# Expert tiles ordered by index within the expert, blanked result rows, and the self attention's first items beside the last tiles

### What does this kernel compute?

```python
def _L0_ffn_ref(hidden_states, router_w, w1, b1, w2, b2):      # mixture of experts
    S, B, H, F, E, K = (512, 2, 256, 512, 8, 2)
    ...
    logits = jnp.einsum('th,eh->te', x, router_w)
    topk_logits, topk_idx = jax.lax.top_k(logits, K)
    probs = jax.nn.softmax(topk_logits, axis=-1)
    combine = combine.at[jnp.arange(T)[:, None], topk_idx].add(probs.astype(x.dtype))
    hmid = jnp.einsum('th,efh->etf', x, w1) + b1[:, None, :]
    hmid = jax.nn.gelu(hmid, approximate=False)
    y = jnp.einsum('etf,ehf->eth', hmid, w2) + b2[:, None, :]
    out = jnp.einsum('eth,te->th', y, combine)
...
def _mha(x, y, ..., causal):                                   # within _L1_xattn_ref
    xn = _ln(x, lnx_g, lnx_b)
    yn = _ln(y, lny_g, lny_b)
    q = jnp.einsum('bsc,hcd->bhsd', xn, wq)
    k = jnp.einsum('btc,hcd->bhtd', yn, wk)
    v = jnp.einsum('btc,hcd->bhtd', yn, wv)
    a = jax.nn.softmax(jnp.einsum('bhsd,bhtd->bhst', q, k) * D ** (-0.5), axis=-1)
    ...
    x_out = x + o @ li1_w + li1_b
    h = jax.nn.gelu(_ln(x_out, ln3_g, ln3_b) @ li2_w + li2_b, approximate=False)
    return x_out + h @ li3_w + li3_b
...
x = x + _L0_xattn_ref(_layernorm(x, axis=-1), ctx_512, ...)    # cross attention
x = x + _L0_ffn_ref(_layernorm(x, axis=-1), ...)
x = x + _L1_xattn_ref(_layernorm(x, axis=-1), ctx_512, ...)    # ln1, self attention, ln2, cross attention
x = x + _L1_ffn_ref(_layernorm(x, axis=-1), ...)               # gated dense feed-forward
```

### What was edited?

It has three parts. Tiles are ordered by their index within the expert (all experts' first tiles, then all second tiles, and so on), and the table of them is made by another sequence of steps, with a transpose on TensorE; a tile's results are stored in slots_y at the rows that it had in slots_x, so tokens need no second index. The buffer slots_y grows to all rows of slots_x and is blanked with zeros by 16 writes, one in each item of the cross attention, 1 MB each, spread over all 128 partitions. The gathers of the first three items wait for 8, 16 and 24 stored tiles instead of 35, and the combination, the norms, the transpose and the query projections of the first items are placed among the last tiles.

```diff
+    idle = E * ROOM + P * (p[:, None] - (TILES - IDLE)) * 1.0
...
-        iota=np.tile(np.arange(40.0), (P, 1)),
         down=np.tile(E - np.arange(float(E)), (P, 1)),
         region=np.tile(float(ROOM) * np.arange(E), (P, 1)),
-        steps=np.tile(float(P) * np.arange(B * S // P), (P, 1)))
+        tile_row=np.tile(LAYERS[:, None] * P + ROOM * np.arange(E), (P, 1, 1)).reshape(P, -1) * 1.0,
+        tile_far=(LAYERS[:, None] * P + ROOM * np.arange(E)).reshape(1, -1) - idle,
+        tile_expert=np.tile(np.arange(E), (P, len(LAYERS))) * 1.0,
+        tile_next=p[:, None] + 1.0, tile_idle=idle)
     at, where = 0, {}
     for n, a in parts.items():
...
+LAYERS = np.arange(B * S // P)
...
+                if is_first(it):
+                    se.wait_ge(c_zero.sem, 1)
+                n = SLOTS // B
+                se.dma_start(slots_y[bass.ds(it * n, n), :].rearrange("r c -> (r c)").rearrange("(p f) -> p f", p=P),
+                             zeros.rearrange("p r c -> p (r c)")[:, 0:n * C // P]).then_inc(c_blank.sem, 16)
...
-        cnt, over, nt, ntc, past, past_nt, eidf, done_, row = carve(
-            wa1[:, 2048:3072], (S, E), (S, E, B * S // P), (S, E), (S, E), (1, 40, E), (1, 40, E), (1, 40), (1, 40), (1, 40))
-        start, gap, jump, in_, in_gap, off = carve(
-            work[:, 9472:10260], (S, E), (S, E), (S, E - 1), (S, TOP * B, E - 1), (S, TOP * B, E - 1), (S, TOP * B))
-        eid, rowid, tail = sb("eid", [1, 40], U32), sb("rowid", [1, 40], U32), sb("tail", [1, E], U32)
+        n_ = len(LAYERS) * E
+        over, count, order, match, found = carve(wa1[:, 2048:3072], (S, n_), (S, n_), (S, n_), (40, 2, n_), (40, 2))
+        eid_row, tail = sb("eid_row", [1, 80], U32), sb("tail", [1, E], U32)
+        eid, rowid = eid_row[0:1, 0:40], eid_row[0:1, 40:80]
         c_ee, c_idx, c_tl, c_routed = (Counter(nc, x) for x in ("ee", "idx", "tail", "routed"))
+        c_found, c_turned = Counter(nc, "found"), Counter(nc, "turned")
         chain = Chain("route", ve)
 
         def top_two(step):
-            iota8 = k["iota"][0:S, 0:E].unsqueeze(1).broadcast_to([S, B, E])
+            iota8 = k["tile_expert"][0:S, 0:E].unsqueeze(1).broadcast_to([S, B, E])
             src = LG[:, :, :]
             for m, oh in ((m1, oh1), (m2, oh2)):
                 step(ve.tensor_reduce(m, src, AX.X, ALU.max))
@@ -825,42 +835,36 @@
                 chain.settle()
             if c_slot.due(B - 1):
                 ve.wait_ge(*c_slot(B - 1))
-            step(ve.tensor_tensor(cnt, next_slot, k["region"][0:S, :], ALU.subtract))
-            n = B * S // P
-            step(ve.tensor_tensor(over, cnt.unsqueeze(2).broadcast_to([S, E, n]),
-                                  k["steps"][0:S, :].unsqueeze(1).broadcast_to([S, E, n]), ALU.is_gt))
-            step(ve.tensor_reduce(nt, over, AX.X, ALU.add))
-            step(ve.tensor_tensor_scan(ntc, k["ones"][0:S, 0:E], nt, 0.0, ALU.mult, ALU.add))
-
-            step(ve.tensor_tensor(past, k["iota"][0:1, :].unsqueeze(2).broadcast_to([1, 40, E]),
-                                  ntc[0:1, :].unsqueeze(1).broadcast_to([1, 40, E]), ALU.is_ge))
-            step(ve.tensor_reduce(eidf, past, AX.X, ALU.add))
-            step(ve.tensor_tensor(past_nt, past, nt[0:1, :].unsqueeze(1).broadcast_to([1, 40, E]), ALU.mult))
-            step(ve.tensor_reduce(done_, past_nt, AX.X, ALU.add))
-            step(ve.tensor_tensor(row, k["iota"][0:1, :], done_, ALU.subtract))
-            step(ve.tensor_scalar(row, row, float(P), None, ALU.mult))
-            step(ve.scalar_tensor_tensor(row, eidf, float(ROOM), row, ALU.mult, ALU.add))
-            step(ve.tensor_copy(rowid[:, :], row))
-            step(ve.tensor_scalar(eidf, eidf, float(E - 1), None, ALU.min))
-            step(ve.tensor_copy(eid[:, :], eidf))
-            ve.tensor_copy(junk[:, word("vector")], eidf[:, 0:1]).then_inc(c_idx.sem, 1)
+            one = k["tile_next"][0:40, :]
+            step(ve.tensor_tensor(over.rearrange("s (i e) -> s i e", e=E),
+                                  next_slot.unsqueeze(1).broadcast_to([S, len(LAYERS), E]),
+                                  k["tile_row"][0:S, :].rearrange("s (i e) -> s i e", e=E), ALU.is_gt))
+            step(ve.tensor_tensor_scan(count, k["ones"][0:S, 0:n_], over, 0.0, ALU.mult, ALU.add))
+            step(ve.tensor_tensor(order, count, over, ALU.mult))
+            chain(ve.scalar_tensor_tensor(match[:, 0, :], order[0:40, :], one, k["tile_expert"][0:40, :],
+                                          ALU.is_equal, ALU.mult))
+            step(ve.scalar_tensor_tensor(match[:, 1, :], order[0:40, :], one, k["tile_far"][0:40, :],
+                                         ALU.is_equal, ALU.mult))
+            step(ve.tensor_reduce(found, match, AX.X, ALU.add))
+            ve.tensor_tensor(found[:, 1:2], found[:, 1:2], k["tile_idle"][0:40, :], ALU.add).then_inc(c_found.sem, 1)
+            ve.wait_ge(*c_turned(0))
+            ve.tensor_copy(eid_row[:, :], psum[0:1, 0, 0:80]).then_inc(c_idx.sem, 1)
+            ve.wait_ge(*c_idx(0))
+
+        def route_tensor():
+
+            te.wait_ge(*c_found(0))
+            for n in range(2):
+                ins = te.transpose(psum[0:1, 0, 40 * n:40 * n + 40], found[:, n:n + 1], ident[0:40, 0:40])
+            ins.then_inc(c_turned.sem, 1)
 
         def route_tokens():
 
             def step(ins):
                 chain(ins)
                 chain.settle()
-            flat = slot[:, :, :].rearrange("p k b -> p (k b)")
-            step(ve.tensor_tensor(start, ntc, nt, ALU.subtract))
-            step(ve.scalar_tensor_tensor(gap, start, -float(P), k["region"][0:S, :], ALU.mult, ALU.add))
-            step(ve.tensor_tensor(jump, gap[:, 1:E], gap[:, 0:E - 1], ALU.subtract))
-            step(ve.tensor_tensor(in_, flat.unsqueeze(2).broadcast_to([S, TOP * B, E - 1]),
-                                  k["region"][0:S, 1:E].unsqueeze(1).broadcast_to([S, TOP * B, E - 1]), ALU.is_ge))
-            step(ve.tensor_tensor(in_gap, in_, jump.unsqueeze(1).broadcast_to([S, TOP * B, E - 1]), ALU.mult))
-            step(ve.tensor_reduce(off, in_gap, AX.X, ALU.add))
-            step(ve.tensor_tensor(off, flat, off, ALU.subtract))
-            step(ve.tensor_copy(idx_all[:, :, :].rearrange("p k b -> p (k b)"), off))
-
+            step(ve.tensor_copy(idx_all[:, :, :].rearrange("p k b -> p (k b)"),
+                                slot[:, :, :].rearrange("p k b -> p (k b)")))
...
         def m_store(j, r, it):
+            at = tile_row(j)
+            if is_item(j, 0):
+                se.wait_ge(*c_blank(0))
             se.wait_ge(*m_yg(j))
-            se.dma_start(slots_y[bass.ds(j * P, P), :], yg[:, r, :]).then_inc(m_st[r].sem, 16)
+            se.dma_start(slots_y[bass.ds(at, P), :], yg[:, r, :]).then_inc(m_st[r].sem, 16)
 
...
                     m_up(*m_up_at)
+                if is_item(it, TILES // R) and u < 2:
+                    if u == 0:
+                        te.wait_ge(*s_wa1(0))
+                    te.wait_ge(*m_gl(TILES - 2 + u))
+                    u_qproj(0, u, ring1.place("q%d" % u, 0))
                 j, r, turn_ = tile_of(it, u, 2)
                 if has(turn_, TILES // R):
                     m_down(j, r, turn_)
+                if is_item(it, TILES // R - 1) and u == R - 2:
+                    te.wait_ge(*m_gtv(TILES - 1))
+                    u_xtr(0, ring1.place("x", 0))
...
+                if is_item(it, TILES // R - 1) and u == R - 2:
+                    u_xcopy(0, ring1.bank("x"))
...
+            last = TILES // R - 1
             for u in range(R):
                 j, r, turn_ = tile_of(it, u, -1)
-                if has(turn_, TILES // R):
+                if is_item(it, last) or is_item(it, last - 1) and u >= R - 2:
+                    for j in {(0, R - 2): (-6, -5), (0, R - 1): (-4, -3), (1, 0): (-2, -1)}.get((it - last + 1, u), ()):
+                        m_weights(TILES + j, j % R, last)
+                elif has(turn_, TILES // R):
                     m_weights(j, r, turn_)
+                a1_front_vector(it - last, u)
...
-        c_g0 = Counter(nc, "gather0", TOP, 16)
+        FRONT = 3
+        c_gf = [Counter(nc, f"gather{b}", TOP, 16) for b in range(FRONT)]
         c_g, c_cmb, c_ib = Counter(nc, "gather", TOP, 16), Counter(nc, "combine", TOP), Counter(nc, "idx_b")
-        yk, yk0 = carve(work[:, 8960:9984], (S, TOP, C), (S, TOP, C))
+        yk, yk1 = carve(work[:, 9024:10048], (S, TOP, C), (S, TOP, C))
+        yk0, = carve(arena[:, 25632:26144], (S, TOP, C))
+        yks = (yk0, yk1, yk)
+
+        def stored(b):
+
+
+            n = min(E * (((b + 1) * S - 1) // P + 1), TILES)
+            for r in range(R):
+                ge.wait_ge(*m_st[r]((n - 1 - r) // R))
 
         def gather(b):
 
-            if is_first(b):
-                for r in range(R):
-                    if m_st[r].due(TILES // R - 1):
-                        ge.wait_ge(*m_st[r](TILES // R - 1))
```

(110 more changed lines are left out.)

### What did one profiled run look like?

How to read it: one execution, slowest core, us unless ns; L and a number is a source line. 1 busy time by engine, 2 the same in 40 slices (tenths; PEclk the granted TensorE clock), 3 DMA queues, 4 the chain that set the end, 5 groups by cost and what they waited for, 6 DMA issues and landing times.

```text
span 1425.6 us, 37956 instructions
## 1 busy us (share of the span) xinstructions
PE 1338.6 (94%) x11646; PEld 1015.3 (71%) x11647; DVE 871.6 (61%) x2370; ACT 728.6 (51%) x2349; POOL 386.2 (27%) x907
## 2 busy tenths in 40 slices
PE   6999999995999759999999989999999999999998
PEld 4777667674899747777766667777777776676666
DVE  6899999986323257777620158888888884223200
ACT  4666666662443337767741246666666665112211
POOL 0112221222000067777410114334343332001000
PEclk9999999996999969999999999999999999999999
DMA  4111111133622100000400000000000000000000
GB/s 109 48 48 53 33 53 47 53 104 102 188 94 70 56 30 21 19 13 19 163 6 1 6 6 13 7 11 8 8 11 5 11 1 1 0 1 1 13 13 26
DMA packets 42428, 52.45 MB, mean 37 GB/s; under 512 B 4681, under 2 KB 35129, under 8 KB 42233
## 3 DMA queue, kind: packets, MB, share of 16 engines
q1 hardware_dynamic: 39288, 44.25, 10.1%
q0 software_dynamic: 3072, 7.34, 1.7%
HBM read 37.69 MB, written 13.89 MB: 36 GB/s over the span
## 4 chain that ended last, share of the span: by engine, by line
PE 60%; issue 18%; DVE 9%; POOL 8%; ACT 2%; DMA 1%; DVEq 1%; POOLq 0%; SPq 0%; ACTq 0%
PE psum L389 9%; PE psum L1526 8%; PE psum L1505 7%; PE psum L358 6%; PE psum L436 5%; PE psum L948 4%; PE psum L970 4%; PE psum L417 4%; PE psum L448 4%; PE psum L430 3%; DVE nmax L365 2%; DVE work L404 2%; PE psum L1284 2%; PE psum L301 2%; POOL work L1066 2%
## 5 line engine op out<-in xcount | busy, mean ns | idle before, releaser
L374 ACT ACTIVATE wa<-psum,nmax 112x375 f32<-112x375 f32 x512 | 286.5, 574 | 124.2 <-DVE nmax L365 122.6
L365 DVE TENSOR_REDUCE nmax<-psum 112x2 f32<-112x750 f32 x256 | 229.7, 934 | 42.9 <-PE psum L358 40.2
L389 PE MATMUL psum<-const,wa 112*125 112x112 f32 x1536 | 239.2, 283 | 3.9 <-DVE work L404 2.4
L389 PEld LDWEIGHTS psum<-const,wa 112*125 112x125 f32 x1536 | 203.8, 190 | 40.2 <-issue 17.8
L404 DVE COPY work<-psum 125x448 f32<-125x448 f32 x256 | 156.7, 613 | 9.9 <-PE psum L389 9.9
L358 PE MATMUL psum<-work 32*112 32x375 f32 x1024 | 119.3, 519 | 5.4 <-issue 3.5
L417 PEld LDWEIGHTS psum<-work 125*32 125x32 f32 x3072 | 71.5, 110 | 69.9 <-issue 43.0
L1526 PE MATMUL psum<-arena 128*112 128x256 f32 x512 | 115.2, 384 | 0.8 <-ACT arena L1515 0.6
L1526 PEld LDWEIGHTS psum<-arena 128*112 128x112 f32 x512 | 91.0, 179 | 23.4 <-issue 2.3
L1517 ACT ACTIVATE arena<-psum,cols 128x448 f32<-128x448 f32 x64 | 39.9, 634 | 130.8 <-PE psum L1526 86.6
L374 ACT ACTIVATION_READ_ACCUMULATOR wa<-psum,nmax (+1 forms) x512 | 105.0, 205 | 0.0
(11 more groups left out here) (230 smaller groups left out, 2427.3 us busy)
## 6 DMA issues: line engine op xcount, KB each, us to landing
work<-slots_x SPq DMA_DIRECT2D x35, 128.0 KB, 2.0
slots_y<-work SPq DMA_DIRECT2D x35, 128.0 KB, 1.7
arena<-in_w1e SPq DMA_DIRECT2D x16, 256.0 KB, 2.7
arena<-in_w2e SPq DMA_DIRECT2D x16, 256.0 KB, 3.2
work<-in_ctxT SPq DMA_DIRECT2D x16, 187.5 KB, 2.4
work<-in_ctx SPq DMA_DIRECT2D x16, 187.5 KB
slots_x<-arena SPq DMA_DIRECT2D x8, 352.0 KB
wa<-in_a_li SPq DMA_DIRECT2D x2, 1024.0 KB, 5.7
```

Of the source, the lines that this page charges most:

```text
L365: ve.tensor_reduce(nmax[:, 2 * p:2 * p + 2], psS[0:S, r:r + 2, 0:L], AX.X, ALU.max, negate=True).then_inc(self.mx.sem, 1)
L374: ae.activation(self.Pr[:, 2 * (p % 4) + i, :], psS[0:S, r, 0:L], ACT.Exp, bias=nmax[:, 2 * p + i:2 * p + i + 1], accum_out=sums[:, bass.d ...
L389: ins = te.transpose(bank[0:LK, i * S:(i + 1) * S], self.Pr[:, 4 * (g % 2) + r, kb * LK:(kb + 1) * LK], ident[0:S, 0:S])
```

### What were the times without the change?

| | before |
|---|---|
| time, median of 3 runs (lowest to highest) | 1424.54 us (1424.43 to 1429.02) |
| the profiled execution's own time, and its span | 1427.42 us, 1425.6 us |
| TensorE matmul busy | 1338.6 us (94%) |
| VectorE busy | 871.6 us (61%) |
| ScalarE busy | 728.6 us (51%) |
| GpSimd busy | 386.2 us (27%) |
| moved by DMA | 52.45 MB, mean 37 GB/s |

### What was predicted before the run?

TensorE was taken to set the pace except at the routing and the self attention's start; -1.6 - 20.5 - 4.3 + 1.7 = -24.7 us gave 1400 us, range 1392 to 1409 (faster 0.94).

### What happened to the run time?

The edit saved 1.5% of the run time.

| | before | after |
|---|---|---|
| median (lowest to highest) | 1424.49 us (1424.28 to 1429.02) | 1404.52 us (1403.04 to 1406.46) |
| profiled execution, its span | 1427.42 us, 1425.6 us | 1406.46 us, 1404.6 us |
| mean granted TensorE clock of the profiled execution | 0.977 | 0.985 |
| moved by DMA | 52.45 MB | 69.26 MB |

The ratio is 0.9849, 95% interval 0.9833 to 0.9865. Timed again beside the experiments, the changed kernel took 1402.24 us where before took 1426.61: ratio 0.9827, 0.9800 to 0.9854. The forecast was 1400 us, a ratio of 0.983.

What follows compares the result with a forecast made beforehand.

Steps and rivals of the forecast that it cites:

- Start of the self attention: Between last second matmul and first scores: serial chain moved beside the tiles, first scores at about 497.5 us, minus 20.5 us.
- the second item: Second item of the self attention: 12.9 us like the later ones instead of 17.2, minus 4.3 us more.
- what remains behind the last matmul (keys and values): Before the first scores: only keys, 1.9 us at full clock, and values, about 1.1 us, remain.
- Added query projections: Among the last expert tiles: the added projections push these tiles by about 0.7 us.
- Routing: Ahead of the first tile's load: 15 dependent VectorE steps, 4.3 us, become eight and a transpose, 2.7 us: minus 1.6 us.
- Blanking writes and larger constants: In the cross attention: 16 more writes of 1 MB and the larger table of constants cost 1 us together.
- the large term: Start of the self attention: first scores at about 497.5 us instead of 518.0, minus 20.5 us.
- the small terms: Routing minus 1.6 us, added query projections plus 0.7 us, blanking writes and larger constants plus 1 us.

### Why was the prediction right, and where its terms were off?

**The main cause.** The kernel is 20 us (1.5%; timed again 24 us, 1.7%) faster because the start of the self attention no longer follows the expert tiles in series. Before, 25.0 us lay between the start of the last tile's second matmul and the first scores: store, gather, combination, two norms, a transpose and projections, the last of them at half clock after TensorE had stood still from 500 to 505 us. After, 4.0 us lie there, all of them TensorE work at full clock. A kernel with all of the change but this overlap was not faster at all (ratio 1.0001, 0.9986 to 1.0016), while the changed kernel had 0.9849 and, timed again, 0.9827. With the tiles in the new order and only the first gathers let go early, the gap went from 25.6 to 17.3 us; the rest needs the combination, norms, transpose and query projections beside the tiles.

**Start of the self attention, forecast minus 20.5 us and minus 4.3 us for the second item: right, the second part softer than it looks.** The gap shrank by 21.0 us and the way from the first to the last scores by 4.8, together 25.8 against 24.8. The forecast asked what remains behind the last matmul (keys and values) and took it at full clock: 16 key matmuls were put at 1.9 us and took 1.77, half of their 3.77 at half clock. The values were put at 1.1 us, a figure for which no row was given, and took 1.72. With the 0.7 us by which the tiles were to grow, the parts come to 3.7 us behind the end of the last matmul, the forecast allowed 4.1 and the trace has 3.6, so that the term was right as a whole and not in each part. Of the 4.8 us nearly 2 are not the overlap's: the kernel with the writes alone, and the one with writes, table and order, took 196.7 and 196.5 us from the first to the last scores against 198.3 in the profile of the kernel before, which had clocks of 0.71 and 0.61 from 520 to 530 us. Measured against the kernel with everything but the overlap, the overlap gave 21.6 and 2.9 us, together 24.5. The Trainium skill (TensorE: Matmul & The Clock Gate, What's actually happening) has the clock at 1.2 GHz after idling and at 2.4 GHz when busy; the traces agree, with 0.50 and 1.00 of full speed in this stretch before and after.

**Added query projections, forecast plus 0.7 us: near.** The tiles' stage grew by 1.6 us, from 133.4 to 135.0. Of that 0.7 is no work of the overlap, since the kernel before with nothing but the blanking writes took 134.2 us for it too, and so did the one with everything but the overlap. The overlap's own share is 0.9 us, near the forecast, and 1.1 us in the second profile.

**Routing, forecast minus 1.6 us: the wrong wait was taken.** The forecast counted the steps on VectorE that make the table and took their end for the start of the first tile's load. The new table is quicker by just that: from 358.05 us to 360.92 on VectorE, 2.9 us where 4.5 were needed (the estimate was 2.7).

```profile
358.05 0.29 DVE L839 TENSOR_TENSOR wa<-LG,const 112x112 f32<-112x112 f32 x1
...
360.69 0.23 DVE L851 CAST eid_row<-psum 1x80 uint32<-1x80 f32 x1 [0.38 <-PE psum L858]
```

But the first tile's load also waits for the last scatter of rows, which starts from the same instructions on VectorE. Its second half is issued at 359.64 us and lands at 362.20. Before, it was issued as early against the table:

```profile
351.79 0.94 POOL L619 DMA_INDIRECT slots_x<-wa,idx_z  x1 [0.30 <-issue]
```

With the same 2.56 us to landing that is 354.35 us, an estimate, only 0.3 us ahead of the table's end at 354.66. The load went out 5.1 us after the table was begun, where it was 5.5 before: 0.4 us gained. The step that failed is that the table was taken for what the load waits for, when a second wait of nearly the same length stood behind it.

**Blanking writes and larger constants, forecast plus 1 us: too low.** In the steady loop the writes are free, as forecast (13 items took 260.7 us without and 260.8 us with them). At the end of the stage they are not: two items' writes fall together with weights, biases and the filling of the row buffer, the DMA engines are full from 305 to 320 us, the scatter of one item's rows holds GpSimd up for 6.7 us instead of 2.2, and the copies behind it on GpSimd hold TensorE up. The stretch from the last context load to the first tile took 3.2 us more, although the routing in it had gained 0.4. The kernel before with the writes alone was 0.35% (4 to 5 us) slower (ratio 1.0020 to 1.0050), 3.0 us of it in this stretch. With the last two writes moved to the first item that stretch was 3.1 to 3.9 us shorter again. Still the whole kernel did not become faster by it (1402.70 us beside 1402.24), so that the pile-up is shown as a loss within its stage, and what the changed kernel would gain without it stays open. The Trainium skill (DMA: Bandwidth & Descriptors, Queues, rings and completion order) says that each DMA engine takes turns between its queues by packets; a scatter from GpSimd's queue that is late while another queue is full, 6.7 against 2.2 us, fits that, but no row here shows the turns themselves.

**A term that wasn't in the sum: the clock at the start.** The first profile of the changed kernel had 0.50 of full clock from 20 to 25 us, the kernel before had 1.00, and the third item's context load was already the whole 4.3 us late that the last one was. Most of this is no fixed cost of the change: a second profile of the same kernel had 0.74 there and lost 0.7 us. But that the change has no part in it isn't shown. All seven profiles of kernels with the blanking writes had less than full clock there, and the one profile without them had 1.00; a single profile can't tell chance from cause. The kernel before, in turn, took 705.8 us from the last scores of the self attention to the end, and both profiles of the changed kernel and the five of the other kernels, with the same code there, show 701.5 to 703.2; its trace has low clocks there (0.61 and 0.71 from 1190 to 1200 us, 0.76 from 1308 to 1313) where the changed kernel's first has 1.00:

```profile
1308.00:1313.00 5.00, 3.35 (x13) 2.54 (x13) 2.47 (x11) 0.36 (x1) 0.74 (x2) 0.76 0.01 3
```

```profile
1286.00:1291.00 5.00, 3.35 (x20) 2.65 (x18) 1.69 (x8) 0.36 (x1) 0.94 (x4) 1.00 0.00 0
```

That the two cancelled in the first pair of profiles (+4.3 and -4.3 us) was luck. The whole came out near the forecast (20 to 24 us gained of 24.7) since the large term had the right size; the small terms were too good by 1.2 (routing), 2 to 4 (writes) and 0.9 us (tiles, of which 0.7 have no cause shown).

### What carries over to other kernels?

When a stage starts with a serial chain, ask which items' inputs are complete before the stage ahead ends, and order that stage so that they are: ordering the tiles by index within the expert, with the writes that it needs, did nothing by itself (ratio 1.0001) but made it possible to hide 21 us. A shortened step gains only what the second wait behind it allows: here 0.4 of 1.6 us. Additional background writes cost nothing here in the steady loop and 3 us at its end, where the DMA engines were full for 15 us; look at the last items of the loop, where other transfers gather, and not at the mean DMA share.

### What did the runs show of the hardware that was not expected?

The granted clock from 20 to 25 us, in eight profiles of kernels whose TensorE work up to there is the same, was 1.00 once, 0.74 or 0.75 twice and 0.50 five times; the last context load, 280 us later, came at 299.9, at 300.4 and 300.6, and at 303.4 to 304.2 us. TensorE had been busy 3.1 to 3.4 us of 5 from 15 to 20 us in all of them. So a short pause there went with no loss in one profile and with one of up to 4.3 us in others. The profile at 1.00 is the only one of a kernel without the blanking writes, so that chance and change are told apart only within one kernel: 0.50 and 0.74 for the changed one. The Trainium skill (TensorE: Matmul & The Clock Gate, What's actually happening) says that the number of slow matmuls at a kernel's start differs between runs of the same kernel. The two profiles of the changed kernel agree: the second pair of its 128x375 matmuls took 1.49 us in the first and 0.81 us in the second:

```profile
13.75 1.49 PE L441 MATMUL psum<-work,first 128*128 128x375 f32 x2
```

```profile
12.64 0.81 PE L441 MATMUL psum<-work,first 128*128 128x375 f32 x2
```

A difference of 3 us between two single profiles of such kernels says nothing until the clock rows of both have been compared.
